# An int8-style feed-forward block: rounding by conversion to int16, maxima over partitions by one product, and a bias added to several tiles at once

**Profile.** The page is one execution under the profiler, slowest core; times in us unless marked ns, Lnnn a source line. Parts: engine busy times, 40 slices in busy tenths (PEclk is TensorE's granted clock), DMA queues, the critical chain, the costliest instruction groups (busy, mean ns, idle before and its releaser), DMA issues.

```text
span 272.1 us, 2461 instructions
## 1 busy us (share of the span) xinstructions
PE 216.4 (80%) x738; PEld 116.3 (43%) x740; DVE 239.5 (88%) x488; ACT 148.1 (54%) x157; POOL 54.9 (20%) x49
## 2 busy tenths in 40 slices
PE   0000497998999999999999989999999639925984
PEld 0000343544444445444444434457888514303662
DVE  4999999999979999659796689999969988998994
ACT  0100002736455599469743699999201449977930
POOL 1000003000046510770331000000020300007991
PEclk9999999999999999999999999999999989985998
DMA  7999990000030001100010100300000000000233
GB/s 230 257 225 257 377 302 0 0 4 0 0 77 0 0 1 39 41 0 1 0 39 0 39 0 2 77 0 0 1 2 0 0 1 0 2 0 1 77 116 119
DMA packets 8350, 15.56 MB, mean 57 GB/s; under 512 B 1648, under 2 KB 3952, under 8 KB 8336
## 3 DMA queue, kind: packets, MB, share of 16 engines
q1 hardware_dynamic: 7408, 14.05, 17.6%
q10 hardware_dynamic: 928, 1.34, 2.4%
HBM read 11.20 MB, written 2.10 MB: 49 GB/s over the span
## 4 chain that ended last, share of the span: by engine, by line
PE 50%; DVE 36%; issue 6%; ACT 4%; DMA 1%; POOL 1%; DVEq 0%; ACTq 0%; POOLq 0%
PE ps L456 24%; PE ps L446 16%; PE ps L474 6%; DVE small L1245 6%; DVE arena L942 3%; DVE small L1003 2%; DVE lh L942 2%; DVE img L1260 2%; DVE wave L1268 2%; PE ps L638 2%; DVE arena L1044 2%; DVE lh L911 1%; DMA img<-in_x 1%; POOL small L349 1%; DVE wave L917 1%
## 5 line engine op out<-in xcount | busy, mean ns | idle before, releaser
L446 PE MATMUL ps<-xnT,winT 128*128 128x512 f32 x128 | 57.2, 595 | 1.3 <-DVE arena L1044 1.3
L456 PE MATMUL ps<-arena,fold 128*128 128x512 f32 x128 | 56.3, 593 | 0.9 <-ACT arena L722 0.9
L1044 DVE SCALAR_TENSOR_TENSOR arena<-ps,par,arena 128x510 f32<-128x510 f32 (+2 forms) x48 | 35.2, 744 | 10.3 <-ACT arena L695 9.1
L456 PEld LDWEIGHTS ps<-arena,fold 128*128 128x128 f32 x128 | 24.2, 190 | 31.4 <-issue 29.7
L446 PEld LDWEIGHTS ps<-xnT,winT 128*128 128x128 f32 x128 | 24.0, 190 | 31.1 <-issue 27.5
L349 POOL TENSOR_TENSOR small<-small 128x4 f32<-128x4 f32 x8 | 8.9, 1112 | 113.7 <-DVE small L1011 113.7
L474 PE MATMUL ps<-woutT,wave 128*128 128x256 f32 x128 | 28.0, 379 | 0.0
L421 PE MATMUL ps<-small,ones_blk 128*128 128x3 f32 (+2 forms) x10 | 2.4, 340 | 30.3 <-DVE lh L942 30.3
L474 PEld LDWEIGHTS ps<-woutT,wave 128*128 128x128 f32 x128 | 24.3, 190 | 4.2 <-issue 1.0
L360 POOL TENSOR_TENSOR arena<-arena,gates 128x512 f32<-128x512 f32 x10 | 13.3, 1361 | 52.8 <-DMA gates<-gate_row 31.8
L1083 DVE TENSOR_TENSOR_SCAN arena<-arena 128x256 f32<-128x256 f32 x32 | 19.9, 675 | 2.0 <-ACT arena L744 1.7
(11 more groups left out here) (122 smaller groups left out, 345.1 us busy)
## 6 DMA issues: line engine op xcount, KB each, us to landing
img<-in_x SPq DMA_DIRECT2D x4, 512.0 KB, 5.6
w_raw<-in_w_t SPq DMA_DIRECT2D x2, 1024.0 KB, 14.4
gates<-gate_row SPq DMA_DIRECT2D x16, 128.0 KB, 2.3
out<-img SPq DMA_DIRECT2D x7, 256.0 KB, 2.1
wave<-in_wd ACTq DMA_DIRECT2D x6, 192.0 KB, 12.2
wave<-in_wd SPq DMA_DIRECT2D x6, 192.0 KB, 13.4
arena<-in_w_x SPq DMA_DIRECT2D x1, 1024.0 KB, 19.1
arena<-in_w_dt_t SPq DMA_DIRECT2D x1, 1024.0 KB, 21.3
```

The costliest lines, as they stand in the source:

```text
L446: last = nc.tensor.matmul(bank(X0 + m % 2 if part == 0 else DZ[m]), lhsT=winT[:, c:c + P], rhs=xnT[:, k * NTOK + g * GRP:k * NTOK + (g + 1 ...
L456: last = nc.tensor.matmul(out, lhsT=w[:, k * stride + at:k * stride + at + P], rhs=xcv[g % 2][:, k * GRP:(k + 1) * GRP], start=k == 0, sto ...
L1044: ins = V.scalar_tensor_tensor(dst[:, :, j:], src[:, :, 0:SIDE - j], w, dst[:, :, j:], MUL, ADD)
```

**Old kernel.**

| What | us |
|---|---|
| median of the runs | 273.91 |
| the profiled execution, its own time | 273.91 |
| span of the profile | 272.1 |
| VectorE busy over the span | 239.5 (88%) |
| TensorE busy over the span | 216.4 (80%) |
| maxima of the tokens: transpose starts, scale is read | 219.00, 220.06 |
| tokens to bf16 on VectorE (chain, L1239 then L1242, twice) | 0.67, 0.69, 0.67, 0.71 |
| VectorE's 16 maxima of GELU results in a row on the chain (L1245) | 17.07, ended at 244.50 |
| maxima of the hidden values: transpose starts, scale is read | 244.74, 246.10 |
| first two chunks of the down stage on the chain (L1265, L1268, twice) | 0.77, 0.98, 1.14, 1.11, ended at 250.74 |
| ScalarE's eight chunks of the down stage (L861), first start and length | 246.69, 14.29 |
| last emission, start and length (L1260) | 268.59, 0.48 |

**Task.**

```python
def _quant_per_tensor(x):
    scale = jnp.maximum(jnp.max(jnp.abs(x)), 1e-6) / 127.0
    return round(x / scale), scale

def _qlinear(x2d, w, b):
    xq, sx = _quant_per_tensor(x2d)
    wq, sw = _quant_per_tensor(w)
    return (xq @ wq.T + b[None, :]) * (sw * sx)

# x: 2048 tokens of 256; w1: 1024 x 256; w2: 256 x 1024
h = h + _qlinear(gelu(_qlinear(layernorm(h), w1, b1)), w2, b2)
```

**Change tried.** ScalarE and VectorE multiply by 1/scale and write int16 (the conversion rounds), and VectorE copies int16 to bf16; the int16 values lie in buffers that are free by then. The maxima over partitions take one product, with the column of maxima broadcast to 128 columns as weights and the identity matrix as moving data, so that every partition gets all 128 maxima, and VectorE reduces them. GpSimd adds the bias to 1, 1, 2, 2, 2, 4 and 4 tiles per instruction. Memsets and semaphores that are no longer used go.

```diff
@@ add_bias (GpSimd)
-                for t in range(SETS * ROWS):
-                    h = img[:, t * SIDE:(t + 1) * SIDE]
-                    pool.tensor_tensor(out=h, in0=h, in1=b2s[:, :], op=ADD).then_inc(b2_added, 1)
+                for a, b in ((0, 1), (1, 2), (2, 4), (4, 6), (6, 8), (8, 12), (12, 16)):
+                    h = img[:, a * SIDE:b * SIDE].rearrange("p (t n) -> p t n", n=SIDE)
+                    pool.tensor_tensor(out=h, in0=h, in1=b2s[:, :].unsqueeze(1).broadcast_to([P, b - a, SIDE]),
+                                       op=ADD).then_inc(b2_added, b - a)
@@ views
+        x16 = winT[:, :].bitcast(i16)
+        h16 = [(0, 8, xnT[:, :].bitcast(i16)), (8, 12, winT[:, :].bitcast(i16)), (12, 16, fold[:, :].bitcast(i16))]
+
+        def h16_view(a, b):
+            t0, t1, buf = [h for h in h16 if h[0] <= a < h[1]][0]
+            return buf.rearrange("p (k n) -> p k n", k=HT)[:, :, (a - t0) * P:(b - t0) * P]
@@ maxima over partitions (TensorE)
-            def turn_maxima(n, cols, b):
+            def spread_maxima(n, cols, b):
                 pe.wait_ge(amax_ready, n + 2)
                 for c in range(cols):
-                    last = nc.tensor.transpose(bank(b)[0:1, c * P:(c + 1) * P], amax[:, c:c + 1], ident[:, :])
-                last.then_inc(amax_turned, 1)
-
-            def spread_maximum(n, cols, b):
-                pe.wait_ge(row_ready, n + 1)
-                nc.tensor.matmul(bank(b)[:, 256:256 + cols], lhsT=one_row[0:1, :], rhs=row[0:1, 0:cols],
-                                 start=True, stop=True).then_inc(amax_spread, 1)
+                    last = nc.tensor.matmul(bank(b)[:, c * P:(c + 1) * P],
+                                            lhsT=amax[:, c:c + 1].broadcast_to([P, P]), rhs=ident[:, :],
+                                            start=True, stop=True)
+                last.then_inc(amax_spread, 1)
@@ the same (VectorE)
-            def row_maximum(n, cols, b):
-                dve.wait_ge(amax_turned, n + 1)
-                V.tensor_reduce(row[0:1, 0:cols], bank(b)[0:1, 0:cols * P].rearrange("p (c n) -> p c n", c=cols),
-                                AX.X, MAX).then_inc(row_ready, 1)
-
             def scales(n, cols, b, scale, inv):
 
                 dve.wait_ge(amax_spread, n + 1)
-                V.tensor_scalar(scale, bank(b)[:, 256:256 + cols], 1e-6, 1.0 / 127.0, MAX, MUL)\
-                    .then_inc(scale_read, 1)
+                link(V.tensor_reduce(top[:, 0:cols], bank(b)[:, 0:cols * P].rearrange("p (c n) -> p c n", c=cols),
+                                     AX.X, MAX))
+                V.tensor_scalar(scale, top[:, 0:cols], 1e-6, 1.0 / 127.0, MAX, MUL).then_inc(scale_read, 1)
@@ rounding of the tokens and of the hidden values (ScalarE)
-                        last = A(dst, src, ACT.Identity, scale=inv_x, bias=magic)
+                        last = A(dst, src, ACT.Identity, scale=inv_x)
...
-                t = hv[:, :, a * P:b * P]
-                A(t, t, ACT.Identity, scale=inv_h, bias=magic).then_inc(h_shifted, 1)
+                A(h16_view(a, b), hv[:, :, a * P:b * P], ACT.Identity, scale=inv_h).then_inc(h_rounded, 1)
@@ the same (VectorE)
-                    link(V.tensor_scalar(tokens[:, :, cb], tokens[:, :, cb], inv_x, MAGIC, MUL, ADD))
+                    link(V.tensor_scalar(rounded[:, :, cb], tokens[:, :, cb], inv_x, None, MUL))
...
-                V.tensor_scalar(quantised[:, :, cb], tokens[:, :, cb], MAGIC, None, SUB).then_inc(xq_ready, 1)
+                V.tensor_copy(quantised[:, :, cb], rounded[:, :, cb]).then_inc(xq_ready, 1)
...
-                    link(V.tensor_scalar(hv[:, :, c0], hv[:, :, c0], inv_h, MAGIC, MUL, ADD))
+                    link(V.tensor_scalar(h16_view(a, b), hv[:, :, c0], inv_h, None, MUL))
...
-                V.tensor_scalar(qv[:, :, c0], hv[:, :, c0], MAGIC, None, SUB).then_inc(hq_ready, 1)
+                V.tensor_copy(qv[:, :, c0], h16_view(a, b)).then_inc(hq_ready, 1)
```

More of the change, by code:

```diff
@@ L83, in build @@
         ones_blk = sb("ones_blk", P)
-        one_row = sb("one_row", P)
         small = sb("small", 248)
@@ L122, in build @@
         amax = cut(4)
-        row = cut(4)
+        top = cut(2)
         s_w = cut(2)
@@ L155, in build @@
         xn = lh
+        i16 = mybir.dt.int16
+        x16 = winT[:, :].bitcast(i16)
[3 more added lines that the diff above has]
+            return buf.rearrange("p (k n) -> p k n", k=HT)[:, :, (a - t0) * P:(b - t0) * P]
         WD = [(wd_buf[:, 0:4608], 4, 128), (wd_buf[:, 4608:5760], 2, 64), (wd_buf[:, 5760:6048], 1, 32)]
@@ L219, in build @@
         amax_ready = sem("amax_ready")
-        amax_turned = sem("amax_turned")
-        row_ready = sem("row_ready")
         amax_spread = sem("amax_spread")
@@ L229, in build @@
         scale_ready = sem("scale_ready")
-        x_shifted = sem("x_shifted")
+        x_rounded = sem("x_rounded")
         xq_ready = sem("xq_ready")
@@ L233, in build @@
         gelu_done = sem("gelu_done")
-        h_shifted = sem("h_shifted")
+        h_rounded = sem("h_rounded")
         hq_ready = sem("hq_ready")
@@ L485, in group @@
                 if g == 2:
-                    turn_maxima(0, 2, OB)
+                    spread_maxima(0, 2, OB)
                 gate_rows(g)
@@ L509, in group @@
                     project(0, g + 1, 3)
-                if g == 2:
-                    spread_maximum(0, 2, OB)
                 if g == 0:
@@ L609, in _ @@
             turn(7, (4, 5))
-            turn_maxima(1, 1, X0)
-            spread_maximum(1, 1, X0)
+            spread_maxima(1, 1, X0)
             pe.wait_ge(wq_ready, 2)
@@ L618, in _ @@
                 if n == 2:
-                    pe.wait_ge(x_shifted, 2)
+                    pe.wait_ge(x_rounded, 2)
                 for t in range(at, at + size, BANK):
@@ L628, in _ @@
                 last.then_inc(up_ready, 1)
-            turn_maxima(2, 1, 0)
-            spread_maximum(2, 1, 0)
+            spread_maxima(2, 1, 0)
             pe.wait_ge(gelu_done, len(UNITS))
@@ L681, in take_turned @@
                         at = k * NTOK + (j - 2 * SETS) * HALF * P
-                        dst = xnT[:, at:at + BANK].rearrange("p (r n) -> p r n", r=HALF)
+                        dst = (x16 if quantise else xnT)[:, at:at + BANK].rearrange("p (r n) -> p r n", r=HALF)
                     if quantise:
-                        last = A(dst, src, ACT.Identity, scale=inv_x, bias=magic)
+                        last = A(dst, src, ACT.Identity, scale=inv_x)
                     else:
@@ L687, in take_turned @@
                 if quantise:
-                    last.then_inc(x_shifted, 1)
+                    last.then_inc(x_rounded, 1)
             def last_tap(g, m):
@@ L895, in constants @@
                 step(V.memset(magic, MAGIC))
-                step(V.memset(minus_magic, -MAGIC))
-                V.memset(one_row[:, :], 1.0).then_inc(consts_ready, 1)
+                V.memset(minus_magic, -MAGIC).then_inc(consts_ready, 1)
                 dve.wait_ge(consts_ready, 1)
@@ L1188, in _ @@
             recur(1, 0, 2)
-            row_maximum(0, 2, OB)
             convolve(3, 0)
@@ L1228, in _ @@
             V.tensor_reduce(amax[:, 0:1], amax_x, AX.X, MAX).then_inc(amax_ready, 1)
-            row_maximum(1, 1, X0)
             link(scales(1, 1, X0, s_x, inv_x))
@@ L1234, in _ @@
             tokens = xnT[:, :].rearrange("p (k n) -> p k n", k=KT)
+            rounded = x16.rearrange("p (k n) -> p k n", k=KT)
             quantised = xq.rearrange("p (k n) -> p k n", k=KT)
@@ L1238, in _ @@
                 if c < 2:
-                    link(V.tensor_scalar(tokens[:, :, cb], tokens[:, :, cb], inv_x, MAGIC, MUL, ADD))
+                    link(V.tensor_scalar(rounded[:, :, cb], tokens[:, :, cb], inv_x, None, MUL))
                 else:
-                    dve.wait_ge(x_shifted, c - 1)
-                V.tensor_scalar(quantised[:, :, cb], tokens[:, :, cb], MAGIC, None, SUB).then_inc(xq_ready, 1)
+                    dve.wait_ge(x_rounded, c - 1)
+                V.tensor_copy(quantised[:, :, cb], rounded[:, :, cb]).then_inc(xq_ready, 1)
             for n, (m, pair, at, size) in enumerate(UNITS):
@@ L1248, in _ @@
             V.tensor_reduce(amax[:, 0:1], amax_h, AX.X, MAX).then_inc(amax_ready, 1)
-            row_maximum(2, 1, 0)
             link(scales(2, 1, 0, s_h, inv_h))
@@ L1264, in _ @@
                 if i < 2:
-                    link(V.tensor_scalar(hv[:, :, c0], hv[:, :, c0], inv_h, MAGIC, MUL, ADD))
+                    link(V.tensor_scalar(h16_view(a, b), hv[:, :, c0], inv_h, None, MUL))
                 else:
-                    dve.wait_ge(h_shifted, i - 1)
-                V.tensor_scalar(qv[:, :, c0], hv[:, :, c0], MAGIC, None, SUB).then_inc(hq_ready, 1)
+                    dve.wait_ge(h_rounded, i - 1)
+                V.tensor_copy(qv[:, :, c0], h16_view(a, b)).then_inc(hq_ready, 1)
                 if i >= 2:
```

**Estimate beforehand.** VectorE was taken to set the pace in the down stage, where the change mostly acts. Down-stage periods -2.7, first two chunks -1.2, up stage -0.5 sum to -4.4 us, giving 269.5 us, range 267.7 to 271.6.

**After the run.** The kernel now needs 0.58% less time.

The changed kernel took 273.27 us (median of 20 runs, 271.56 to 274.85) against 274.86 us before (20 runs, 273.12 to 276.22): ratio 0.9942, 95% interval 0.9923 to 0.996. It is 1.6 us faster, where 4.4 us were forecast, and outside the range.

A forecast was written before the change was run, and what follows sets the result against it.

The forecast's parts named there:

- The copy from int16 costs at most 1.2 us for 2048 elements: Down stage, VectorE: an int16-to-bf16 copy of 2048 elements takes at most 1.2 us, twice 0.68 less one start.
- The period of two tiles falls from 2.36 to about 1.9 us and saves 2.7 us: Down stage: TensorE and ScalarE, no longer VectorE, set a period of about 1.9 us; six periods save 2.7 us.
- The first two chunks lose 1.2 us: Start of the down stage: the first two chunks, 4.0 us on VectorE, get about 1.2 us shorter.
- The half clock at the start stays, and little of it comes back: Down stage's start: still at half clock; TensorE then has work without gaps, which recovers little.
- The up stage saves 0.5 us: Up stage: two faster copies save 0.5 us.
- The new maxima are worth about zero: Maxima over partitions: two hand-overs fewer, but the full product with 128 weight columns costs more; about zero in sum.
- The rival, int16 converted at one element per cycle, 278 us: Down stage, VectorE: copy about twice 1.2 us, period about 3.2, kernel about 278 us; slower by over 1% had 5%.
- The rival that the copy costs what the old write does (1.65 us), 273 us: Down stage, VectorE: the copy merely costs what the write does, so 273 us remains; within 1% had 11%.

**Why the prediction was wrong.**

**Main cause.** The change forecast as a help, merging GpSimd's bias additions, takes back about two thirds of what the rest of the change gains. With the additions back in sixteen instructions of one tile, and all else of the change kept, the kernel took 269.92 us, ratio 0.9827 (0.9783 to 0.987), against 0.9942 (0.9923 to 0.996) with the whole change. Merging alone, in the kernel before, made it slower: 1.0115 (1.0076 to 1.0153). By the ratios it costs 1.15% both ways, about 3.2 us, of the 1.73%, about 4.7 us, that the change without it gains (4.4 us by the medians).

**How.** VectorE's cast from int16 to bf16 doesn't share with GpSimd; it waits until the running GpSimd instruction ends, and then takes its own 0.5 to 0.7 us. In the changed kernel a cast of 2048 elements issued at 256.15 ended at 258.37, 0.54 us behind a GpSimd instruction of 1024 elements that ended at 257.83; the next ended 0.55 us behind the next such instruction. The same cast took 0.68 us with no additions, 1.11 to 1.26 beside instructions of one tile (0.72 us each when they don't wait themselves), 0.97 and 1.75 beside those of two tiles, 2.06 and 2.22 beside those of four, and 4.25 beside one of eight, again ending 0.56 us behind it. So the wait is what is left of the one instruction that is running, and its length is the bound, not the total: the total fell from 14.40 to 11.78 us by merging, and the kernel got slower. The Trainium skill, "SBUF — State Buffer", section "Who interferes with whom", says that copies, casts and single-source scalar operations in a two-port mode and GpSimd hold a shared pair of ports for a whole instruction, so that the other is blocked rather than slowed; the lengths above agree.

**How it reached the end.** VectorE takes its work in order: cast the next tiles, then finish ("emit") earlier ones. A blocked cast holds back both the next products and the emissions. No emission waited for an addition itself: the ninth tile's started at 262.45, its addition had ended at 257.83. TensorE was busy for 3.67 of 5.60 us in the middle of the down stage of the changed kernel, and for 5.63 of 5.70 in the answering stretch with sixteen additions; the stage took 21.73 and 19.73 us (22.38 before the change).

**Step by step.**

- *The copy from int16 costs at most 1.2 us for 2048 elements.* Right, when alone: 0.68 us. The Trainium skill, "VectorE: DVE Perf Modes", section on the perf-mode tier table, has 693 ns for two-byte floats; the runs show it for int16 in and bf16 out.
- *The period of two tiles falls from 2.36 to about 1.9 us and saves 2.7 us.* This is the step that failed. The prediction had read that 1024 elements took VectorE 1.11 us beside GpSimd and 0.68 after it, but it built the price of the new copy from the 0.68 alone and put the wait for GpSimd's longer instructions at nothing. Measured, two copies took 2.22 and 2.06 us, and from TensorE's second product group on the stage took 18.17 us, against 18.29: 0.1 us saved of 2.7. With sixteen additions the casts followed one another at 257.01, 258.83 and 260.65, a period of 1.82 us, so the forecast period was right for the kernel without merging; that part took 16.17 us, 2.1 saved. That this kernel's time, 269.92 us, is so near the 269.5 forecast is in part luck: its down stage saved 2.65 us of the 3.9 forecast, and its span ended 0.7 us sooner behind the last emission, which nobody forecast.
- *The first two chunks lose 1.2 us.* Mis-sized: to the start of the second product group VectorE went from 4.09 to 3.56 us. The second rounding to int16 took 1.22 us beside GpSimd and 0.74 with no additions.
- *The half clock at the start stays, and little of it comes back.* Right, and it stayed longer: until 7.4 us into the stage, against 6.3 before. With unread products ahead of the stage that kept the granted clock at 1.00, the stage took 20.44 us instead of 21.73; the rest of the loss stayed.
- *The up stage saves 0.5 us.* VectorE's part did (2.93 to 2.39 us from its first write to the product that waits for its second). Only 0.23 us remained at the next maxima, since TensorE ran its next six products on the chain at half clock for longer, 2.75 us against 2.46.
- *The new maxima are worth about zero.* At the same clock they gain 0.2 us each. For the hidden values, at half clock, it was 1.58 us before and 1.39 after, from the last reduction to where the scale is read. For the tokens the two profiles show 1.27 and 1.29 us, but the first at full clock and the second at half for most of it; the changed kernel with sixteen additions had them at full clock, and took 1.06.
- *The rival, int16 converted at one element per cycle, 278 us,* did not come about: a free copy took 0.68 us and not 2.4.
- *The rival that the copy costs what the old write does (1.65 us), 273 us,* has the measured time, 273.27, by another road. The six copies of 2048 elements took 1.75, 0.97, 2.22, 2.06, 0.68 and 0.68 us: some cost more than the write and some much less, as GpSimd left them.

**What stays open.** In the profiles the down stage accounts for 2.0 of the roughly 3.2 us with the new rounding and 1.7 with the old. Single profiles do not locate the rest: ahead of the stage they differ by 1 to 2 us in code that is the same, with different stretches at half clock. Over the runs, the granted clock averaged over the span was lower with merging (median 0.965 against 0.971 with the new rounding, 0.957 against 0.969 with the old); whether the waits lower it is not shown. The 0.8 us that the changed kernel saved behind its last emission (3.03 to 2.26 us) is not explained either. It does not go with one part of the change: the old kernel with merged additions had 2.25 us, the changed one with sixteen additions 2.33, and the changed one with extra products ahead of the stage 3.04.

**What to carry to other kernels.**

Before merging small GpSimd instructions that run beside VectorE, look for VectorE instructions that are longer beside GpSimd than without it; each may wait for all that is left of the GpSimd instruction that is running, so bound the wait by the longest one and not by the sum. Here, with VectorE on the path and slack on GpSimd, small pieces were the better choice even at a higher total (14.40 us against 11.78). When two parts of a change meet on one engine, price each with the other in place.

**What was not expected of the hardware.**

- VectorE operations lengthened beside GpSimd (the cast of 2048 elements 0.68 to between 0.97 and 4.25 us, the float32-to-bf16 write of 2048 elements 1.21 to between 1.51 and 2.59, the rounding of 1024 elements 0.74 to 1.22), while the emission, which reads one tile from PSUM and one from SBUF (and a scale), stayed at 0.47 to 0.49 us.
- The waits run both ways: GpSimd's addition of one tile took 0.72 us undisturbed and 1.71 beside float32 writes, and the same sixteen took 18.59 us beside these and 14.40 beside the shorter casts.
- Merging saves GpSimd little. Its shortest additions were 0.72 us for 256 elements, 2.36 for 1024 and 4.52 for 2048; from the last two, an estimate is 2.1 ns per element and about 0.2 us per instruction. Nine instructions less are then worth some 1.8 us of GpSimd's time, which was not on the path. The shortest of 512 elements, 1.45 us, ran beside a cast and may hold a wait; by the estimate it needs 1.3. The mean of 256 elements in the profile before, 1.20 us with the waits in it, had suggested a much larger saving.
